# Embedding field: two of each tile's four scaled angles move to ScalarE, and its work on the next pair goes ahead of this pair's exponentials

**Trace summary.** The page is one execution under the profiler, slowest core; times in us unless marked ns, Lnnn a source line. Parts: engine busy times, 40 slices in busy tenths (PEclk is TensorE's granted clock), DMA queues, the critical chain, the costliest instruction groups (busy, mean ns, idle before and its releaser), DMA issues. The chain is left out here.

```text
span 4446.0 us, 49693 instructions
## 1 busy us (share of the span) xinstructions
PE 3514.1 (79%) x13870; PEld 2082.9 (47%) x13871; DVE 3251.3 (73%) x7629; ACT 1872.7 (42%) x4058; POOL 1879.7 (42%) x1391
## 2 busy tenths in 40 slices
PE   4554777665889999899999998977358888888676
PEld 2223323233444444455444444545347766677564
DVE  5985888875999999334999942248888888888255
ACT  3864655541245454343555553321024434444311
POOL 0000588861277777461777775000023333333200
PEclk7785788875999999899999998986665555555555
DMA  0002000001122232110222231000000000000000
GB/s 24 0 0 66 13 1 1 1 6 46 38 66 69 67 81 71 37 46 19 74 75 76 73 80 36 1 6 20 13 2 0 0 0 0 0 0 0 4 7 10
DMA packets 68808, 125.68 MB, mean 28 GB/s; under 512 B 31156, under 2 KB 32886, under 8 KB 66936
## 3 DMA queue, kind: packets, MB, share of 16 engines
q0 software_dynamic: 32768, 67.17, 6.0%
q1 hardware_dynamic: 35832, 56.18, 4.5%
HBM read 122.75 MB, written 0.52 MB: 28 GB/s over the span
## 5 line engine op out<-in xcount | busy, mean ns | idle before, releaser
L2511 POOL DMA_INDIRECT pkm_got<-in_pk_rows,pkm_rows x1024 | 1084.4, 1059 | 614.4 <-issue 312.1
L2039 POOL TENSOR_TENSOR gat_e<-gat_e,gat_cnt 128x2048 f32<-128x2048 f32 x64 | 351.5, 5493 | 1046.0 <-DVE gat_e L2063 1046.0
L2805 ACT ACTIVATE pkm_e_now<-pkm_ps_l 128x512 f32<-128x512 f32 x512 | 305.6, 597 | 608.0 <-PE pkm_ps_l L2596 549.5
L2596 PE MATMUL pkm_ps_l<-pkm_simT,pkm_pick 128*128 128x512 f32 x1024 | 543.4, 613 | 1.3 <-DVE pkm_y_now L3157 0.7
L1986 PE MATMUL gat_ps_a<-graph_feat,gat_turned 128*128 128x5 f32 x2048 | 431.0, 339 | 133.1 <-ACT gat_turned L2023 133.1
L2572 PE MATMUL pkm_ps_kv<-pkm_w_now,pkm_table 128*128 128x512 f32 x1024 | 527.7, 597 | 2.1 <-DVE pkm_w_now L3135 2.1
L1986 PEld LDWEIGHTS gat_ps_a<-graph_feat,gat_turned 128*128 128x128 f32 x2048 | 431.5, 315 | 161.0 <-ACT gat_turned L2023 160.2
L1084 PE MATMUL treeo_ps<-tree_w,treeo_x_now 128*128 128x512 bf16 x1536 | 370.1, 405 | 127.5 <-DVE treeo_handed L1147 115.3
L3135 DVE SCALAR_TENSOR_TENSOR pkm_w_now<-pkm_ps_m,pkm_e_now 128x512 f32<-128x512 f32 x512 | 348.7, 681 | 113.0 <-PE pkm_ps_kv L2572 99.9
L1104 ACT ACTIVATE treeo_by_act<-treeo_ps,tree_gates 128x64 f32<-128x64 f32 x1280 | 279.5, 332 | 206.4 <-PE treeo_ps L1084 175.5
L3148 DVE TENSOR_REDUCE pkm_mx<-pkm_ps_m 128x1 f32<-128x128 f32 (+7 forms) x128 | 97.0, 758 | 350.9 <-PE pkm_ps_m L2638 350.9
(11 more groups left out here) (658 smaller groups left out, 6731.0 us busy)
## 6 DMA issues: line engine op xcount, KB each, us to landing
pkm_table<-in_pk_table SPq DMA_DIRECT2D x128, 256.0 KB, 2.7
pkm_got<-in_pk_rows,pkm_rows POOLq DMA_INDIRECT x1024
gate_raw<-in_tree_w SPq DMA_DIRECT2D x16, 512.0 KB, 8.4
pkm_pick<-in_pk_pick SPq DMA_DIRECT2D x1, 2048.0 KB
conv_ids<-in_ids SPq DMA_DIRECT2D x2, 512.0 KB, 6.0
emb_pos<-in_positions SPq DMA_DIRECT2D x1, 1024.0 KB
keys_src<-in_edges SPq DMA_DIRECT2D x1, 1024.0 KB
keys_dst<-in_edges SPq DMA_DIRECT2D x1, 1024.0 KB
```

Source lines behind the costliest of these rows:

```text
L2039: g.tensor_tensor(e1[:, hd, :], e2[:, hd % 2, :], cnt[:, r, :], ALU.mult).then_inc(weighted, 1)
L2511: g.indirect_dma_start(got[:, q % GOT_RING, k, :], None, d["pk_rows"], bass.IndirectOffsetOnAxis(ap=rows[:, r, i, k:k + 1].bitcast(U32), a ...
L2596: pe.matmul(ps_l[:, n % 2, :], pick[:, c, :], simT[:, u % 2, hh, :], start=True, stop=True).then_inc(l_made, 1)
L2805: a.activation(e_now[:, n % 2, :], ps_l[:, n % 2, :], ACT.Exp).then_inc(exp_done, 1)
```

**Old kernel.**

- median of the runs: 4446.63 us
- profiled execution, its own time: 4447.79 us
- its span in the trace: 4446.0 us
- busy in the whole span: TensorE 79%, VectorE 73%, ScalarE 42%, GpSimd 42%
- last copy of the field out of PSUM, from the span's start: 333.42 us

**Computes.**

```python
xd = continuous_positions[:, None, :] - center[..., None]
basis_total = jnp.zeros((B, S, P), dtype=jnp.float32)
for s in range(N_SCALES):
    width = abs_w * multiscale_widths[s] + 1e-05
    z = xd / width[..., None]
    basis = jnp.exp(-0.5 * z * z) * jnp.cos(phase[..., None] + TWO_PI * z)
    basis_total = basis_total + basis * (amp_scale[..., None] * scale_weights[s] ** 2)
semantic_field = jnp.einsum('bsp,bsd->bpd', basis_total, amps)
```

**Modification.** ScalarE makes the scaled angles 0 and 1 of each tile with an Identity activation that takes scale and shift; VectorE makes 2 and 3, and waits for ScalarE's before it rounds. VectorE makes the distances of both tiles of a pair first. ScalarE's angles and squares of pair p+1 are issued ahead of the exponentials and sines of pair p.

```diff
@@ -733,9 +733,10 @@
             fieldT = f.sb("fieldT", [D, T])
             ps = f.ps("ps", [P, 2 * B, 512])
             turned = [f.ps(f"turned{k}", [P, 4, D]) for k in range(4)]
-            names = ["far_ready", "wave_ready", "squares", "bells", "sines", "basis_ready", "pairs_done",
+            BY_ACT = (0, 1)
+            names = ["far_ready", "act_waves", "wave_ready", "squares", "bells", "sines", "basis_ready", "pairs_done",
                      "amp_ready", "whole_step", "field_kept", "turned_ready"]
-            (far_ready, wave_ready, squares, bells, sines, basis_ready, pairs_done, amp_ready, whole_step,
+            (far_ready, act_waves, wave_ready, squares, bells, sines, basis_ready, pairs_done, amp_ready, whole_step,
              field_kept, turned_ready) = [f.sem(n) for n in names]
             block = f.block()
             N = B * PAIRS
@@ -750,12 +751,15 @@
                         t = 2 * p + u
                         v.tensor_scalar(far[:, r, u, :], pos[:, t // TB, :], center[:, t:t + 1], None,
                                         ALU.subtract).then_inc(far_ready, 1)
+                    for u in range(2):
+                        t = 2 * p + u
                         v.wait_ge(far_ready, t + 1)
-                        for k in range(SCALES):
+                        for k in range(len(BY_ACT), SCALES):
                             w = v.tensor_scalar(wave[:, r, u, k, :], far[:, r, u, :], inv[:, t, k:k + 1], shift[:, t:t + 1],
                                                 ALU.mult, ALU.add)
                         w.then_inc(whole_step, 1)
                         v.wait_ge(whole_step, 2 * t + 1)
+                        v.wait_ge(act_waves, len(BY_ACT) * (t + 1))
                         v.tensor_scalar(whole[:, :, :], wave[:, r, u, :, :], MAGIC, MAGIC, ALU.add,
                                         ALU.subtract).then_inc(whole_step, 1)
                         v.wait_ge(whole_step, 2 * t + 2)
@@ -788,16 +792,28 @@
 
             @block.scalar
             def _(a):
-                for p in range(N):
+                def waves_and_squares(p):
                     r = p % 2
                     if p >= 2:
+                        a.wait_ge(sines, 2 * (p - 1))
                         a.wait_ge(pairs_done, p - 1)
                     for u in range(2):
                         t = 2 * p + u
                         a.wait_ge(far_ready, t + 1)
+                        for k in BY_ACT:
+                            a.activation(wave[:, r, u, k, :], far[:, r, u, :], ACT.Identity, scale=inv[:, t, k:k + 1],
+                                         bias=shift[:, t:t + 1]).then_inc(act_waves, 1)
+                    for u in range(2):
+                        t = 2 * p + u
                         for k in range(SCALES):
                             a.activation(bell[:, r, u, k, :], far[:, r, u, :], ACT.Square,
                                          scale=inv[:, t, k:k + 1]).then_inc(squares, 1)
+
+                waves_and_squares(0)
+                for p in range(N):
+                    r = p % 2
+                    if p + 1 < N:
+                        waves_and_squares(p + 1)
                     for u in range(2):
                         t = 2 * p + u
                         a.wait_ge(squares, SCALES * (t + 1))
```

**Outcome.** New time over old: 1.0232, so slower.

The changed kernel takes 4549.62 us (median of 4 runs, 4545.45 to 4555.81) against 4446.46 us before in the same series, a ratio of 1.0232 with a 95% interval of 1.0219 to 1.0245. It is slower by 103 us.

What follows compares the result with a forecast made beforehand. A serial loop from TensorE's end of one pair to the next bounds the kernel: 47.0 us against 30.8, 97 us over six pairs, plus 2 to 3 for the first, together about 100: 4547 us, between 4538 and 4561.

Steps and rivals of the forecast that it cites:

- The prediction's main rival: TensorE's completion never holds ScalarE up; its 29.5 us sets the pace, eight pairs gain 11 us, 4436 us; faster: chance 0.01.
- One reason in the prediction: Angles and squares of pair p+1 write pair p-1's buffers, so both wait until TensorE has finished pair p-1.
- a gain of 1.4 us a pair: Field stage taken by busy time alone: VectorE falls to near 27.9 us a pair, ScalarE grows to 29.5.
- The four angles: Loop term on ScalarE: four more operations of the squares' size, 4.2 us a pair.
- The matmuls: Loop term on TensorE: a pair's matmuls, 15.9 us.
- the forecast 47.0: Time from TensorE's end of pair p-1 to its end of pair p: 47.0 us in place of 30.8.
- the forecast's four terms: In series: angles 4.2 us; squares, exponentials, first sine with table loads 21.7; first product, second amplitudes 5.1; matmuls 15.9.
- the 30.8 us that it took off: Old period of a pair, from squares of successive pairs starting 30.81 us apart; the loop adds 16.2 us.
- forecast 2 to 3: First pair's sines wait for the second pair's squares on ScalarE, estimated at 2 to 3 us.
- forecast 97: Six pairs, the second to the seventh, each pay 16.2 us more for the loop: 97 us.
- The table load that the range allowed: Possible ScalarE table load for the new operations, 1.3 us a pair, adding about 9 us.

**Why the prediction was right, and which terms of its sum were off.**

The prediction was 4547 us, slower by about 100; the kernel took 4549.62 us, slower by 103.

**The cause is a loop in series, and it was forecast.** The field is summed over eight pairs of token tiles, and the buffers hold two pairs. ScalarE's squares and angles for pair p+1 overwrite the buffers of pair p-1, and in the changed kernel both wait until TensorE has finished pair p-1. The change puts them ahead of pair p's exponentials in ScalarE's in-order queue, so pair p's exponentials, sines, product and matmuls wait as well. Before, the wait was for pair p-2, and a pair took 30.9 us, VectorE's own work. After, TensorE's starts lie 47.9 us apart (from 121.12 to 408.54 us over six periods), and six periods of 17 us more are 102 of the 106 us by which the field ends later. With this order alone, all angles left on VectorE, the kernel took 4523.0 us, 77 us more than before. With the squares put back behind the sines and the angles on ScalarE waiting only for VectorE's products, it took 4442.61 us, as before the change. The prediction's main rival, that TensorE's completion would never hold ScalarE up, did not come about: it held ScalarE up by 18 us in each of six pairs.

**One reason in the prediction holds for the squares alone.** The prediction let the angles wait for TensorE because of their buffer. TensorE reads only the buffer of the squares; the angles' buffer is read last by VectorE's product, and the wait for the matmuls is how the kernel is written. With the angles waiting for the products in place of the matmuls, and the squares left ahead, the kernel took 4524.66 us, 25 less than the changed kernel.

The page "TensorE: Matmul & The Clock Gate" of the Trainium skill, in its paragraph on engine queue depths, calls the queues of ScalarE and VectorE strict FIFO. This trace agrees: with the exponentials' squares ready since the pair before, ScalarE still sat idle 17.99 us ahead of the angles that stood first.

**The busy-time reading would have missed it.** The prediction set aside a gain of 1.4 us a pair, ScalarE's 29.5 us of work against 30.9. The work did move: VectorE has some 3 us less a pair, and ScalarE's work is 29.8 us. Where the loop was opened, with the squares put back, the period was 29.72 us, 1.2 less than before, but the whole field ended only 1.4 us earlier (332.05 for the last copy out of PSUM, against 333.42): ScalarE then sets the pace, so TensorE waits 8.79 us for the eighth pair's sines and product, where the kernel before ran the eighth pair's matmuls right behind the seventh's.

**Two terms were sized too small.** The four angles were taken at the squares' price, 4.2 us a pair. They hold the squares back by 4.54 us: one takes 1.227 us where a square takes 1.134. By "ScalarE: Activation LUTs" of the Trainium skill, section "What ACT_TABLE_LOAD costs", each operand that is a pointer to one value a partition adds about 93 ns; the angles have two, scale and shift, the squares one, and the trace's difference is 93 ns. The matmuls were taken at 15.9 us; here they took 16.2 to 16.6. Together the loop is 47.9 us in place of the forecast 47.0, 5 us over six pairs. Two small slips stand beside them: the forecast's four terms, 4.2, 21.7, 5.1 and 15.9, add up to 46.9, and the 30.8 us that it took off is the spacing of ScalarE's squares, where TensorE's starts lay 30.9 apart.

**The sum by pieces.** The first pair's matmuls start 2.6 us later (forecast 2 to 3). Six periods of 47.9 in place of 30.9 us give 102.0 (forecast 97). From the start of the seventh pair's matmuls to the last copy it is 30.9 us in place of 29.4. These make 106.0 us, and the field's last copy is 106.0 us later. The rest of the program, which the change doesn't touch, took some 3 us less, and that makes up the difference from the spans' 103.2. In the traces of the six kernels of this case that rest took 4109 to 4117 us, so 3 us there say nothing of the change; that the kernel's 103 lies closer to the forecast of about 100 than the field's own 106 does is chance. The table load that the range allowed for the new operations did not come: ScalarE has none ahead of the angles.

**What the prediction did not see** is that the other half of the change costs time too. It named only the new order. With the angles on ScalarE in the old order, behind the wait for the matmuls two pairs back, the kernel took 4507.72 us, 62 more than before (the field alone 57.7). VectorE makes the angles of the next pair ahead of this pair's products; once it needs ScalarE for those, the products wait for TensorE's completion of the pair before, and a pair takes 39.35 us. The two costs, 77 and 62 us, do not add up to 139: they are two paths from the same release by TensorE to the same products, and the longer one, 47.9 us, sets the period. In the changed kernel VectorE had done with the shorter path and still waited 8.23 us a pair for the sine.

**The wait that looks like the cause is not.** In the changed kernel VectorE waits 71.9 us for ScalarE's angles. With the angles freed from TensorE's completion and the squares still ahead, that wait fell to 3.6 us, but the kernel still took 4524.66 us; the wait for the sines grew by 40 us in its place. What was gained is the 4.5 us that the angles had on the loop, times six pairs: the period fell to 43.3 us and the field ended 27.8 us earlier.

"Perfetto Trace Analysis" of the Trainium skill, section "Optimization Strategy", says that the same gap repeating on an engine that should be saturated can mean too little memory on the chip to allocate the next tile, by the number of buffers or the size of the tiles. The trace fits: the gap ahead of the angles is 17.98 to 18.33 us in each of six pairs, and it ends with the matmuls that read the half of the squares' buffer that ScalarE is to overwrite. But two halves were enough: with the squares put back and the angles waiting only for the products, the gap was gone. A third half was not tried.

**What to carry to other kernels.**

Before work for the next item is put ahead in an in-order queue, ask what its buffer waits for: with two buffers that is the item just before the current one, and all that stands behind in the queue then waits for it too. Add the pieces from that completion round to the next one; if the sum exceeds the busiest engine's work, the loop sets the period, here 47.9 us against 30. Moving work to an idler engine does the same if the engine that gave it away must wait for the result ahead of its own older work. And the longest wait in the list need not be the one to remove: the 71.9 us wait, all but removed, gave back 25 us.

**What the runs showed of the hardware.**

The same 32 matmuls of a pair took 14.00 us in one place of the changed kernel and 16.23 to 16.58 in the others, and the clock that TensorE was granted goes with it. The eighth pair's began 0.64 us behind the seventh's, and the granted clock was 1.00 (2.4 GHz) from the first to the last of them. The fifth pair's, 16.24 us, came after 31.57 us of idle time: the granted clock had fallen to 0.50 (1.2 GHz), was 0.50 for the first 4.00 us, 0.86 in the next 2.00 and 1.00 from there on. In the kernel before, after 14.96 us of idle time, it had fallen to 0.50 as well; there it was 0.53 in the first 4.00 us and 1.00 in the next 2.00, and the matmuls took 15.85 us.

That the longer idle time made these matmuls longer is not shown. With the new order alone, every pair from the second to the seventh came after the same 27.04 us of idle time, and its matmuls took 15.39 to 16.89 us: the granted clock of the first 4.00 us was 0.64 in the shortest and 0.50 in the longest, which was still at 0.54 in the 2.00 us after. So this term of the loop, taken from the kernel before as 15.9 us, came out between half a microsecond less and one more with one and the same gap ahead of it.
